# Context attention: bringing the row maxima into the query stack by transfers through device memory

**Profile.** The page is one execution under the profiler, slowest core; times in us unless marked ns, Lnnn a source line. Parts: engine busy times, 40 slices in busy tenths (PEclk is TensorE's granted clock), DMA queues, the critical chain, the costliest instruction groups (busy, mean ns, idle before and its releaser), DMA issues. The chain is left out here.

```text
span 1513.3 us, 44749 instructions
## 1 busy us (share of the span) xinstructions
PE 1250.0 (83%) x17559; PEld 878.7 (58%) x17559; DVE 1022.8 (68%) x2390; ACT 813.5 (54%) x1334; POOL 511.0 (34%) x544
## 2 busy tenths in 40 slices
PE   5983799999999999999998669997996877662795
PEld 2761256666666666666665447775773654442695
DVE  3771878888888888888886256665774443336796
ACT  1552267777777777777776542223552764442122
POOL 3314766665566665566650030001311000003000
PEclk9895579999999999999999859998997998975798
DMA  4003333323233232333320020004701799903300
GB/s 116 2 0 88 116 113 113 108 94 103 94 113 113 89 110 85 113 113 113 107 74 2 2 84 1 1 0 135 199 0 63 215 251 251 253 21 134 87 2 25
DMA packets 57880, 140.12 MB, mean 93 GB/s; under 512 B 21104, under 2 KB 30688, under 8 KB 56832
## 3 DMA queue, kind: packets, MB, share of 16 engines
q1 hardware_dynamic: 57728, 137.88, 30.7%
HBM read 92.65 MB, written 0.95 MB: 62 GB/s over the span
## 5 line engine op out<-in xcount | busy, mean ns | idle before, releaser
L933 DVE TENSOR_REDUCE c_thirds<-c_ring 112x1 f32<-112x500 f32 x768 | 480.9, 669 | 93.7 <-PE c_ring L807 91.1
L1027 ACT ACTIVATE c_P<-c_psE 125x896 f32<-125x896 f32 x384 | 351.1, 919 | 122.2 <-PE c_psE L850 120.1
L807 PE MATMUL c_ring<-c_Kst,c_Qst 64*112 64x500 f16 x768 | 173.1, 396 | 17.9 <-DVE c_thirds L933 12.5
L850 PE MATMUL c_psE<-c_Qst,c_Kst 64*125 64x112 f16 x3072 | 169.0, 230 | 17.6 <-ACT c_P L1027 9.8
L754 POOL TENSOR_TENSOR c_k_hi<-c_keys_f,c_one 128x500 f16<-128x500 f32 x96 | 97.9, 1020 | 220.7 <-ACT c_keys_f L1000 182.0
L862 PE MATMUL c_psO<-c_P,c_V 125*32 125x168 f32 x3072 | 170.2, 315 | 0.0
L850 PEld LDWEIGHTS c_psE<-c_Qst,c_Kst 64*125 64x125 f16 x3072 | 118.9, 134 | 75.7 <-ACT c_P L1027 46.8
L725 POOL TENSOR_TENSOR c_ctx_lo<-c_ctx_f,c_ctx_hi 128x500 f16<-128x500 f32 x96 | 108.9, 1135 | 7.5
L757 POOL TENSOR_TENSOR c_k_lo<-c_keys_f,c_k_hi 128x500 f16<-128x500 f32 x96 | 108.8, 1133 | 7.5
L865 PE MATMUL c_psO<-c_P,c_V 125*32 125x56 f32 x3072 | 108.9, 214 | 0.0
L865 PEld LDWEIGHTS c_psO<-c_P,c_V 125*32 125x32 f32 x3072 | 100.5, 111 | 10.6
(11 more groups left out here) (317 smaller groups left out, 2550.8 us busy)
## 6 DMA issues: line engine op xcount, KB each, us to landing
c_ctx_f<-in_ctxT SPq DMA_DIRECT2D x32, 750.0 KB
c_Kst<-c_k_hi SPq DMA_DIRECT2D x64, 375.0 KB
c_ctxT<-in_ctxT SPq DMA_DIRECT2D x32, 750.0 KB, 24.5
c_rows<-in_ctx SPq DMA_DIRECT2D x32, 672.0 KB
c_Kst<-c_k_lo SPq DMA_DIRECT2D x32, 375.0 KB
c_Qst<-c_q_hi SPq DMA_DIRECT2D x64, 56.0 KB
m_spread<-m_flat SPq DMA_DIRECT2D x8, 392.0 KB, 7.9
c_mask<-in_mask SPq DMA_DIRECT2D x32, 82.0 KB
```

The costliest lines, as they stand in the source:

```text
L807: nc.tensor.matmul(ring[k % Units.RING][0:PT, 0:THIRD], Qst[v][strips[half], g, 2 * half:2 * half + 2, :], Kst[v][strips[half], g, THIRD * ...
L850: mm = nc.tensor.matmul(psE[0:CHUNK, units.slot(h, unit), half, PT * g:PT * (g + 1)], Kst[u][rows, g, CHUNK * c:CHUNK * (c + 1)], Qst[u][r ...
L933: nc.vector.tensor_reduce(thirds[:, tile, third:third + 1], ring[k % Units.RING][0:PT, 0:THIRD], AX.X, ALU.max).then_inc(max_read, 1)
L1027: nc.scalar.activation(P[:, c % P_SLOTS, :, :].rearrange("p g (a n) -> p a g n", a=2), psE[0:CHUNK, units.slot(u % 2, ("exp", c)), :, 0:2 ...
```

**Timings so far.**

| | before |
|---|---|
| measured time, median of 3 | 1509.39 us (1506.67 to 1512.12) |
| the profiled execution | 1515.08 us, span 1513.3 us |
| TensorE busy | 1250.0 us (83%) |
| VectorE busy | 1022.8 us (68%) |
| ScalarE busy | 813.5 us (54%) |
| GpSimd busy | 511.0 us (34%) |
| queue of SyncE's transfers | 57728 packets, 30.7% of 16 engines |

**Reference program.**

```python
def _L0_xattn_ref(q, k, v, W_q, W_k, W_v, W_o, b_o):   # q 32x56x128, k = v = context 32x1500x128
    qh = jnp.einsum('bsd,hdk->bhsk', q, W_q)            # 16 heads of 8
    kh = jnp.einsum('bsd,hdk->bhsk', k, W_k)
    vh = jnp.einsum('bsd,hdk->bhsk', v, W_v)
    scores = jnp.einsum('bhqk,bhsk->bhqs', qh, kh) * inv_sqrt_dk
    attn = jax.nn.softmax(scores, axis=-1)
    ctx = jnp.einsum('bhqs,bhsk->bhqk', attn, vh)
    ctx = ctx.transpose(0, 2, 1, 3).reshape(b, s, h * d_k)
    return ctx @ W_o.T + b_o
```

**Modification.** The "shift" unit is gone from TensorE's and ScalarE's programs and from the rotation of the two slots. `top` is stored turned into a tensor in device memory, and its even and odd rows are then loaded into rows 0 and 64 of the next `Qst`. The sign moves to the key stack: its rows are filled with -1 in place of 1. SyncE waits for `top` at the start of a step, before the load of the next context; it waits for the store to land after the loads of the query stack, and issues the two loads and then the stacking of the keys. VectorE's next `top` waits for the store, and the next scores wait for the two loads.

```diff
-    PER_STEP = {"exp": CHUNKS, "V": 3, "K": 3, "shift": 1, "den": 1, "y": 1}
-    PLAN = {0: [("K", 0)], 2: [("K", 1)], 4: [("K", 2), ("shift", 0)], 5: [("den", 0)],
+    PER_STEP = {"exp": CHUNKS, "V": 3, "K": 3, "den": 1, "y": 1}
+    PLAN = {0: [("K", 0)], 2: [("K", 1)], 4: [("K", 2)], 5: [("den", 0)],
             6: [("V", 0)], 8: [("V", 1)], 10: [("V", 2)], 11: [("y", 0)]}
...
         top = sb("c0_top", [PT, 8], F16)
-        ident_f16 = sb("c0_ident_f16", [128, 128], F16)
+        top_turned = nc.dram_tensor("c0_top_turned", (2, 8, PT), F16, kind="Internal").ap()
...
+                if has(s, -1, B - 1):
+                    sp.wait_ge(top_made, s + 2)
+                    sp.dma_start(top_turned[h].rearrange("c p -> p c"), top[:],
+                                 allow_slow_non_contiguous=True).then_inc(top_saved, 16)
                 if has(s, -3, B - 4):
                     sp.wait_ge(ctx_split, 3 * (s + 4))
                     sp.dma_start(ctx_f32[:], dram["ctxT"][s + 4]).then_inc(ctx_loaded, 16)
...
                     sp.dma_start(Qst[v][0:128:64, :, :, :], zeros[0:2]).then_inc(stacked[1 - h], 16)
-                    if not first:
-                        stack_keys()
+                if has(s, -1, B - 1):
+                    sp.wait_ge(top_saved, 16 * (s + 2))
+                    wait_pos(sp, e_ready, CHUNKS * s)
+                    for half in range(2):
+                        sp.dma_start(Qst[(u + 1) % SLOTS][64 * half:64 * half + 1, :, 2 * half:2 * half + 2, :],
+                                     top_turned[h, half:8:2, :]).then_inc(shift_made[h], 16)
+                if units.has("K", s) and not first:
+                    stack_keys()
...
-            fills = ((ones, 1.0), (zeros[:], 0.0), (own_head[:], 0.0),
+            fills = ((ones, -1.0), (zeros[:], 0.0), (own_head[:], 0.0),
...
-            def shift(s, u, i, k):
-                h, unit = u % 2, ("shift", k)
-                pe.wait_ge(top_made, s + 2)
-                if s == -1:
-                    pe.wait_ge(ident_made, 1)
-                units.wait_free(pe, s, h, i, unit)
-                for half in range(2):
-                    for g in range(GROUPS):
-                        mm = nc.tensor.matmul(psE[:, units.slot(h, unit), half, PT * g:PT * (g + 1)],
-                                              top[:, 2 * g + half:2 * g + half + 1].to_broadcast([PT, 128]),
-                                              ident_f16[0:PT, 0:PT], start=True, stop=True)
-                mm.then_inc(ready["shift"], 1)
...
                 if c == 0:
-                    units.wait_read(pe, s - 1, i, ("shift", 0))
+                    pe.wait_ge(shift_made[1 - h], 32 * (s // 2 + 1))
...
-                    wait_pos(dve, ready["shift"], s + 2)
+                    wait_pos(dve, top_saved, 16 * (s + 2))
                     nc.vector.tensor_reduce(top[:], thirds[:], AX.X, ALU.max).then_inc(top_made, 1)
...
-            def move_shift(s, u, i, k):
-                h, unit = u % 2, ("shift", k)
-                units.wait_ready(act, s, i, unit)
-                for half in range(2):
-                    row = slice(64 * half, 64 * half + 1)
-                    moved = nc.scalar.activation(Qst[(u + 1) % SLOTS][row, :, 2 * half:2 * half + 2, :],
-                                                 psE[row, units.slot(h, unit), half, 0:BLK].rearrange(
-                                                     "p (g j s) -> p g j s", g=GROUPS, j=2), ACT.Copy, scale=-1.0)
-                moved.then_inc(read["shift"], 1)
```

More of the change, by code:

```diff
@@ L555, in has @@
     def has(kind, s):
-        low, high = {"exp": (0, B), "V": (-1, B - 1), "K": (-3, B - 3), "max": (-2, B - 2), "shift": (-1, B - 1),
+        low, high = {"exp": (0, B), "V": (-1, B - 1), "K": (-3, B - 3), "max": (-2, B - 2),
                      "den": (2, B + 1), "y": (2, B + 1)}[kind]
@@ L564, in count @@
     def count(self, kind, k, s, i):
-        turn = {"exp": s, "V": s + 1, "K": s + 3, "shift": s + 1, "den": i - 1, "y": i - 1}[kind]
+        turn = {"exp": s, "V": s + 1, "K": s + 3, "den": i - 1, "y": i - 1}[kind]
         return self.PER_STEP[kind] * turn + k + 1
@@ L647, in context_attention @@
         rden_made = sem("c0_rden_made")
-        k_hi_made, k_split, top_made, ident_made = (sem(f"c0_{n}") for n in (
-            "k_hi_made", "k_split", "top_made", "ident_made"))
+        k_hi_made, k_split, top_made, top_saved = (sem(f"c0_{n}") for n in (
+            "k_hi_made", "k_split", "top_made", "top_saved"))
+        shift_made = [sem(f"c0_shift_made{v}") for v in range(2)]
         max_ready, max_read, av_done, o_moved, heads_made = (sem(f"c0_{n}") for n in (
@@ L868, in weighted_values @@
                 mm.then_inc(av_done, 1)
-            make = {"V": values, "K": keys, "shift": shift, "den": denominators, "y": output}
+            make = {"V": values, "K": keys, "den": denominators, "y": output}
             def step(s, u, i):
@@ L965, in _ @@
             core.wait_small(act, "c0")
-            nc.scalar.copy(ident_f16[:], core.ident[:]).then_inc(ident_made, 1)
             nc.scalar.activation(wk_hi[:].rearrange("k (r g) -> k r g", g=GROUPS), by_row(wk), ACT.Copy,
@@ L1017, in move_denominators @@
                                psE[:, units.slot(u % 2, ("den", 0)), 0, 0:BLK]).then_inc(read["den"], 1)
-            move = {"V": move_values, "K": move_keys, "shift": move_shift, "den": move_denominators}
+            move = {"V": move_values, "K": move_keys, "den": move_denominators}
             def step(s, u, i):
```

**Estimate beforehand.** TensorE was taken to set the pace, busy 94.13 of 100 us; removing the shift would save 18 us plus 8 us, 26 us, with the new transfers hidden, giving 1484 us, range 1471 to 1508.

**Outcome.** New time over old: 1.2028, so slower.

The changed kernel takes 1816.3 us (median of 4 runs, 1812.29 to 1823.46), the kernel before 1510.76 us beside it: a ratio of 1.2028, 95% interval 1.1978 to 1.2079. The forecast was 1484 us. The profiled execution took 1815.02 us, with a span of 1813.3 us. Times are medians of all runs; ratios and their intervals use the fast runs alone, since some runs of any of these kernels come out a per cent or so slower.

What follows compares the result with a forecast made beforehand.

Steps and rivals of the forecast that it cites:

- The step that failed: Turned store on the transfer queue: 896 two-byte packets at the mean 0.10 us each over 16 engines, an estimated 5.6 us.
- the chain: Turned store, landing and two short loads on the transfer queue: ends perhaps 12 us after the maxima, needed some 20 us later.
- The prediction's own way to a slower kernel: Two-byte packets cost several times the mean or gather on few engines: 23 us a step, near 1605 us; slower 0.16.
- the stacking of the keys is hardly delayed: Key stacking on the transfer queue, issued at 416.45 us before the change: hardly delayed, queue under 60% busy.
- the term: Shift removed from all 32 steps: 18 us plus 8 us, 26 us saved, all on TensorE's path.
- the 18 us forecast: Shift between two score groups on TensorE: 0.57 us lost in each of 32 steps, 18 us in all.
- 8 forecast: TensorE's waits for ScalarE's two shift copies in steps with denominators: about 0.55 us each, 8.0 us over 15 waits.

**Why the prediction was wrong.**

**Main cause, shown.** The kernel became 20% slower because its new store writes 896 pieces of two bytes, packed side by side, into 1.8 KB of device memory in every step. Added alone to the kernel before, with nobody reading it, that store took it from 1505.56 to 1830.91 us. With the same 896 pieces 512 bytes apart, the kernel before with the store took 1504.65 us, and 64 bytes apart 1501.54 us. The whole change with the tensor spread out took 1504.39 us against 1509.79 for the kernel before, in place of 1816.3. So neither the number of pieces, nor their size, nor that they go to device memory is enough by itself; it takes two-byte pieces at neighbouring addresses. Why they hold the memory is not shown: a memory that takes such writes to one short stretch one after the other would do this, and 16.3 us over 896 pieces would then be 18 ns each, an estimate.

**How the hold becomes time.** In one step of the changed kernel the 896 pieces passed the transfer queue within 0.8 us, but SyncE saw the store landed only 16.3 us after its issue (14.1 to 17.9 us over the 32 stores). Spread out, the same pieces landed after 3.0 us. In those 16.3 us all transfers together moved 31 GB/s, against 132 GB/s with the pieces spread, and packets of the context load took about 2.8 us each, where the mean packet of all sizes was 0.10 us before. TensorE stopped for 8.26 us inside a group of eight products with no wait in it. Over the steps, from the first row of maxima to the last, TensorE's idle time went from 37 us (638.5 less 601.55 busy) to 270 us (936.1 less 665.62), and its busy time rose by 64 us at a granted clock of 0.82 in place of 0.98. Together that is 298 of the 300 us by which the traces differ. Of the 270 us idle, 161 us are stands with nothing to wait for that the profile shows, and in 77 us TensorE waits for ScalarE's exponentials, where it was 2 us before: ScalarE stands too.

**What the engines lack in these stands stays open.** One reading of TensorE's stand is that it lacks a block of instructions. The Trainium skill ("Runtime: NRT & Kernel Launch", section "Instruction fetch mechanics") has each engine stream its program in blocks of 16 KiB by a transfer queue of its own; the trace agrees in size, 1.97 MB in 120 instruction packets. No instruction packet was served in the 16.3 us of the hold, where three were with the pieces spread, and that speaks for the reading. But in the whole stretch from 402.0 to 424.8 us none was served either, and TensorE went on at 420.95, inside it. So the end of this stand is not the arrival of a recorded instruction packet, and no run isolates what it is.

```profile
DMA packets 1057, 0.68 MB, mean 30 GB/s; under 512 B 945, under 2 KB 946, under 8 KB 1057
## 3 DMA queue, kind: packets, MB, share of 16 engines
q1 hardware_dynamic: 1057, 0.68, 70.5%
```

**The step that failed.** The prediction priced the store by the mean time of a packet on the queue, 0.10 us, 896 of them over 16 engines, 5.6 us, and concluded that a chain which stays inside the step costs nothing. The price was of the wrong thing. On the queue the pieces cost far less than that, 0.8 us in all; the landing, at 16.3 us, came three times as late as priced, and the pieces' own time on the queue does not show it. But even so the chain was in time: the loads were issued 14 us ahead of the scores that need them, and TensorE waited for them once in the whole kernel, 0.4 us. The failure was to look only at who waits for the store's result, and to put at nothing, without a reason, what the store does to everything else that uses device memory while it drains: 30.2 us a step in place of 20.6. The prediction's own way to a slower kernel, a chain that outlasts the step at 23 us a step, is not what happened either: with every wait of the changed kernel kept and only the store not turned (112 pieces of 16 bytes) it took 1497.61 us, ratio 0.9944 (0.991 to 0.9979). It also held that the stacking of the keys is hardly delayed; in the step looked at it began 20 us after the store's issue, where in the kernel before it began 11.7 us after the context load's.

**Small pieces as such.** With the same 896 pieces sent from on-chip memory straight into the query stack the kernel took 1509.59 us, ratio 1.0042 (1.0006 to 1.0079). By the Trainium skill ("DMA: Bandwidth & Descriptors", section "Why small descriptors are slow (HBM only)") transfers inside on-chip memory are spared the penalty of small descriptors, and this run agrees, though the spread-out store to device memory showed no penalty either. By the same page of the Trainium skill (section "Specifications") pieces under 512 bytes are done as read-modify-write. Alone that would not tell the two stores apart, both of two-byte pieces, 1830.91 and 1504.65 us.

**What was right in direction.** Taking the shift off TensorE and ScalarE does pay: 26 us were forecast. With the store not turned the kernel gained 0.56%, about 8 us, and with the tensor spread out 0.77%, about 12 us, or 5 between the medians. In the traces 31 steps took 619.3 us with the store not turned and 622.6 us with the tensor spread out, against 638.5 us before, a saving of 19 and 16 us; in the two traces that keep the shift and have the harmless spread-out store added, they took 635.8 and 637.2 us. So the term was too large, by a factor of two or more against the measured times of the whole kernel. Its parts were read rightly: with the store not turned TensorE is busy 13.0 us less in the steps (588.59 in place of 601.55), its waits before the shift's products (5.1 us) are gone, together the 18 us forecast, and so are its waits for the two copies (7.2 us, 8 forecast). What the prediction left out is that VectorE takes part of it back: TensorE's waits for the reduction of the maxima products, with the kernel before in the first row and the unturned store in the second, rise by 4.7 us.

```profile
PE c_ring L807 <- DVE c_thirds L933: 11.4, 19, 0.7
```

```profile
PE c_ring L817 <- DVE c_thirds L930: 16.1, 19, 1.1
```

**What to carry to other kernels.**

A turned store to device memory in pieces of an element each is dangerous when the pieces are neighbours. Give each piece 64 bytes of its own, store in rows, or send the columns inside on-chip memory, and measure which. When a transfer is added off the critical path, ask what else uses the memory that it writes. Count a store until it has landed, and not until its packets have left the queue. A sign to look for is an engine that stands on "issue" in the middle of a group with no wait, while the transfer queue is nearly full and moves little.

**What the runs showed of the hardware.**

- Two-byte writes to packed addresses of device memory: 896 of them passed the queue in 0.8 us, landed after 16.3 us and held up other traffic in between (one step; 14.1 to 17.9 us over all). At 64 or 512 bytes apart they landed after 3.0 us and no cost was seen. Nor was one seen with 112 pieces of 16 bytes side by side, which landed after 1.4 us; but at 18 ns each, the estimate from the 896, these would hold for 2 us only, so that run does not tell whether 16-byte neighbours wait for each other.
- While such a store drains, TensorE, ScalarE and VectorE can stand and go on together, near the landing: at 452.68 to 452.76 us in one step, and in the step before ScalarE, VectorE and SyncE within 0.08 us, 1.5 us after TensorE. What they wait for stays open. ScalarE began its exponential at 422.47 us, 1.1 us after the score products that resumed at 420.95 had ended at 421.32.
- The share of a queue's busy time says nothing of its throughput: 93.6% with 31 GB/s here, 45.9% with 132 GB/s when the pieces were spread.
